# Attention's output projection and residual addition made tile by tile instead of once for four tiles

**Trace summary.** How to read it: one execution, slowest core, us unless ns; L and a number is a source line. 1 busy time by engine, 2 the same in 40 slices (tenths; PEclk the granted TensorE clock), 3 DMA queues, 4 the chain that set the end, 5 groups by cost and what they waited for, 6 DMA issues and landing times. The chain is left out here.

```text
span 1211.0 us, 23426 instructions
## 1 busy us (share of the span) xinstructions
PE 1104.9 (91%) x8014; PEld 617.1 (51%) x8014; DVE 955.0 (79%) x979; ACT 895.1 (74%) x2228; POOL 900.6 (74%) x762
## 2 busy tenths in 40 slices
PE   5899999999999885799999998998799999997995
PEld 2444545455454442456666665433466666665442
DVE  3799999999999993888888885244888888885255
ACT  2888898898989761588888888422588888888443
POOL 1699999999999973899888895001899888895601
PEclk8799999999999898999999999999999999999998
DMA  6321313223131203111001000000111001100002
GB/s 191 137 93 56 123 49 126 75 73 117 32 139 49 91 1 62 45 26 28 18 24 26 24 23 11 9 0 0 29 26 28 23 19 26 26 21 11 1 1 70
DMA packets 41727, 58.31 MB, mean 48 GB/s; under 512 B 7386, under 2 KB 28612, under 8 KB 41668
## 3 DMA queue, kind: packets, MB, share of 16 engines
q1 hardware_dynamic: 41668, 57.57, 15.9%
HBM read 40.51 MB, written 2.36 MB: 35 GB/s over the span
## 5 line engine op out<-in xcount | busy, mean ns | idle before, releaser
L1234 DVE TENSOR_TENSOR_SCAN hb<-dA,pB 128x1024 f32<-128x1024 f32 x128 | 290.6, 2282 | 14.4 <-PE pB L531 9.1
L1567 POOL TENSOR_TENSOR hb<-hb,csb 128x1024 f32<-128x1024 f32 x104 | 244.2, 2363 | 16.2 <-DVE hb L1234 16.1
L1600 POOL TENSOR_TENSOR qk<-t 128x1024 f32<-128x1024 f32 x64 | 151.2, 2362 | 110.2 <-DVE t L1353 110.2
L550 PE MATMUL pY<-hb,ident 128*128 128x512 f32 x464 | 222.0, 597 | 4.2 <-POOL hb L1565 4.1
L1112 ACT ACTIVATE P<-P,less 128x128 f32<-128x128 f32 x512 | 198.1, 392 | 1.4 <-DVE less L1374 1.4
L939 ACT ACTIVATE dA<-delta,nA 128x510 f32<-128x510 f32 x256 | 164.5, 708 | 25.7 <-DVE hb L1234 22.4
L1628 POOL TENSOR_TENSOR P<-P,rs 128x1024 f32<-128x1024 f32 x64 | 121.4, 1897 | 55.0 <-DVE rs L1389 54.8
L686 PE MATMUL pA<-wqkv,hT 128*128 128x512 f32 x256 | 128.6, 627 | 28.7 <-ACT qk_sq L1085 21.4
L550 PEld LDWEIGHTS pY<-hb,ident 128*128 128x128 f32 x464 | 84.6, 191 | 82.6 <-issue 69.8
L1623 POOL TENSOR_TENSOR qk<-qk,rn 128x1024 f32<-128x1024 f32 x64 | 121.8, 1903 | 5.0
L1225 DVE TENSOR_TENSOR pB<-du,pB 128x1024 f32<-128x1024 f32 x80 | 96.9, 1211 | 8.7 <-PE pB L534 4.3
(11 more groups left out here) (166 smaller groups left out, 2508.0 us busy)
## 6 DMA issues: line engine op xcount, KB each, us to landing
csb<-c_rows SPq DMA_DIRECT2D x64, 512.0 KB, 3.8
Vm<-V SPq DMA_DIRECT2D x64, 128.0 KB, 2.4
hT<-xT SPq DMA_DIRECT2D x64, 64.0 KB, 1.8
xin<-in_L_attn_x SPq DMA_DIRECT2D x8, 256.0 KB, 4.3
x0T<-xT SPq DMA_DIRECT2D x2, 1024.0 KB, 11.4
out<-rows SPq DMA_DIRECT2D x8, 256.0 KB, 3.6
wqkv<-in_L_ffn_wqkv SPq DMA_DIRECT2D x2, 768.0 KB
w1f<-in_L_ffn_w SPq DMA_DIRECT2D x2, 341.0 KB
```

The source lines that it names most:

```text
L550: mm = nc.tensor.matmul(pY[:, q // NG, :], ident[:], hb[HB[q]][:, k, :], start=False, stop=(q % NG == NG - 1 and k == states - 1), skip_gr ...
L1234: nc.vector.tensor_tensor_scan(hb[HB[q]][:].rearrange("p k t -> p (k t)"), dA[q % NDA][:].rearrange("p k s t -> p (k s t)"), pB[:, q % 2]. ...
L1567: nc.gpsimd.tensor_tensor(state[:], state[:], csb[:, q % NG], ALU.mult).then_inc(hc_done, 1)
L1600: nc.gpsimd.tensor_tensor(qk[j][:], t1[j % 2][:], t2[j % 2][:], ALU.add).then_inc(A["qk_rotated"], 1)
```

**Starting point.**

| what | value |
|---|---|
| time, median of 3 runs | 1214.01 us (1213.08 to 1214.91) |
| the profiled execution, its own time | 1212.8 us |
| its span | 1211.0 us |
| PE busy over the span | 1104.9 us (91%) |
| DVE, ACT, POOL busy | 955.0 (79%), 895.1 (74%), 900.6 (74%) us |
| projection, L777, all instructions | 128, median 592 ns each |
| projections, first and last start | 539.9 and 1131.4 us |
| addition, L1395, waiting for the projection | 10.1 us in 16 times |

**Reference program.**

```python
def _layer(x, wqkv, qs, ksc, wo, lg, lb, w1, b1, w2, b2):
    h = shift_token(x)                       # second half of the channels one token later
    q, k, v = jnp.split(h @ wqkv, 3, axis=-1)
    q, k, v = (to_heads(q), to_heads(k), to_heads(v))      # 8 heads of 64
    q = l2norm(q) * qs
    k = l2norm(k) * ksc
    q, k = rotary_xpos(q, k)
    o = local_attention(q, k, v)             # windows of 64, looking one window back
    x = x + o @ wo                           # 512 -> 128: the projection and addition
    h = shift_token(x)
    h = (h - h.mean(-1)) / jnp.sqrt(h.var(-1) + 1e-05) * lg + lb
    a, g = jnp.split(h @ w1 + b1, 2, axis=-1)
    return x + a * jax.nn.gelu(g) @ w2 + b2
```

**Change tried.** The projection and its addition are called once for each tile, one tile after its mixing, on a quarter of pE and oT. The projection now stands behind the q and k product in each tile's step on TensorE (ahead of the mean and the variance), the addition behind the rotation in each tile's step on VectorE. The mixing of every tile waits for the addition of the tile before it, and the semaphores projected and x_updated count tiles instead of pairs.

```diff
-        ATT_PER_LAYER |= {n: PAIRS for n in "projected x_updated".split()}
+            projected x_updated""".split()}
...
+        def first_half_tile(i, j, o=3):
+            return xT[0:64, bass.ds(2 * i + j // 2, 1), o + 128 * (j % 2):o + 128 * (j % 2) + 128]
+
+        def second_half_tile(i, j, o=4):
+            return xT[64:128, bass.ds(2 * i + j // 2, 1), o + 128 * (j % 2):o + 128 * (j % 2) + 128]
...
             def mean(l, n, vs):
-                pe.wait_ge(A["x_updated"], A0["x_updated"] + n + 1)
+                pe.wait_ge(A["x_updated"], A0["x_updated"] + XB * (n + 1))
...
                 def mix(n, j):
                     if not below(t, 1):
                         pe.wait_ge(A["o_copied"], A0["o_copied"] + t)
-                    if j == 0 and not below(n, 1):
-                        pe.wait_ge(A["x_updated"], A0["x_updated"] + n)
+                        pe.wait_ge(A["x_updated"], A0["x_updated"] + t)
...
-                def project(i):
-                    pe.wait_ge(A["o_copied"], A0["o_copied"] + XB * (i + 1))
+                def project(n, j):
+                    pe.wait_ge(A["o_copied"], A0["o_copied"] + XB * n + j + 1)
                     for c in range(HP):
-                        mm = nc.tensor.matmul(pE[:], f["wo"][:, c, :], oT[:, c, :], start=(c == 0), stop=(c == HP - 1))
+                        mm = nc.tensor.matmul(pE[:, 128 * j:128 * j + 128], f["wo"][:, c, :], oT[:, c, 128 * j:128 * j + 128],
+                                              start=(c == 0), stop=(c == HP - 1))
                     mm.then_inc(A["projected"], 1)
 
                 def step(i):
                         if at(n):
                             qk_rows(n, k)
+                        n, k = tile_at(i, j, -1)
+                        if at(n):
+                            project(n, k)
                         if at(i - 1):
                             if j == 3:
                                 variance(l, i - 1, v_before)
                             if j == 2:
                                 mean(l, i - 1, v_before)
-                            if j == 0:
-                                project(i - 1)
...
-                project(PAIRS - 1)
+                project(PAIRS - 1, XB - 1)
...
-                def add_x(n):
-                    dve.wait_ge(A["projected"], A0["projected"] + n + 1)
-                    if l == 0 and below(n, 1):
+                def add_x(n, j):
+                    dve.wait_ge(A["projected"], A0["projected"] + XB * n + j + 1)
+                    if l == 0 and j == 0 and below(n, 1):
                         dve.wait_ge(x0_saved, 32)
-                    nc.vector.tensor_tensor(first_half(n), seqs(pE[:])[0:64], first_half(n), ALU.add)
-                    nc.vector.tensor_tensor(second_half(n), seqs(pE[:])[64:128], second_half(n), ALU.add
+                    part = pE[:, 128 * j:128 * j + 128].unsqueeze(1)
+                    nc.vector.tensor_tensor(first_half_tile(n, j), part[0:64], first_half_tile(n, j), ALU.add)
+                    nc.vector.tensor_tensor(second_half_tile(n, j), part[64:128], second_half_tile(n, j), ALU.add
                                             ).then_inc(A["x_updated"], 1)
...
                         if at(n):
                             rotate(t + 5, k)
-                        if j == 0 and at(i - 1):
-                            add_x(i - 1)
+                        n, k = tile_at(i, j, -1)
+                        if at(n):
+                            add_x(n, k)
```

More of the change, by code:

```diff
@@ L225, in build @@
             length_factors inverse_length qk_rotated qk_unit qk_turned qkT_copied
-            scores masked maxima exps sums_inverse p_normalised p_turned pT_copied v_copied mixed o_copied""".split()}
-        ATT_PER_LAYER |= {n: PAIRS for n in "projected x_updated".split()}
+            scores masked maxima exps sums_inverse p_normalised p_turned pT_copied v_copied mixed o_copied
+            projected x_updated""".split()}
         LN_PER_STAGE = {n: PAIRS for n in "mean centred squared variance log_variance rstd normalised".split()}
@@ L1424, in attention @@
                 norm_out(l, PAIRS - 2)
-                return lambda: add_x(PAIRS - 1)
+                return lambda: add_x(PAIRS - 1, XB - 1)
             def feed(l, attention_add):
@@ L1483, in feed @@
                 attention_add()
-                dve.wait_ge(ATT["x_updated"], PAIRS * (l + 1))
+                dve.wait_ge(ATT["x_updated"], TILES * (l + 1))
                 norm_center(l, PAIRS - 1)
@@ L1653, in _ @@
             for n in range(PAIRS):
-                pool.wait_ge(ATT["x_updated"], PAIRS * DEPTH - PAIRS + n + 1)
+                pool.wait_ge(ATT["x_updated"], TILES * (DEPTH - 1) + XB * (n + 1))
                 if n > 0:
```

**Estimate beforehand.** The prediction took TensorE's work to bound the attention loop. Its terms, +5 of work, +9 of waiting, -7 of idle time and -3 at the layers' ends, summed to +4 us: 1217.5 us, range 1208 to 1225.

**Effect.** The edit cost 1.4% of the run time.

| | median | range | runs |
|---|---|---|---|
| before | 1214.46 us | 1213.08 to 1215.19 | 4 |
| with the change | 1230.53 us | 1230.15 to 1232.10 | 4 |

The ratio is 1.0139, with a 95% interval of 1.0124 to 1.0154: 16 us slower. The profiled execution took 1232.1 us with a span of 1230.3 us, 19.3 us more than the profiled one of before. The prediction was 1217.5 us, with 1208 to 1225 as its range.

A forecast was written before the change was run, and what follows sets the result against it.

The forecast's parts named there:

- TensorE's work sets the pace: Attention loop of both layers: TensorE, busy 31.84 of 32.70 us, bounds it; time taken from other engines counts only where TensorE waits.
- The added work: Four small projections on TensorE would take 3.72 us instead of 3.43 us: +0.3 us a period, some +5 us over 16 periods.
- The third tile's wait: Mixing waits for the addition behind VectorE's rotation, which starts 0.93 us later: about +0.7 us a period, +9 us in all.
- The idle time that comes back: TensorE's 0.9 us idle a period, mostly waiting for ScalarE, should mostly vanish: -0.5 us a period, about -7 us.
- The term for the layers' ends: Last projection of each layer takes 0.93 instead of 3.43 us, partly offset by one more small one: -1.5 us a layer, -3 us.
- The strongest case on the other side: Additions are ready in time, so the 9 us do not appear and all idle time goes: 1207 us; chance of faster 0.27.

**Why the prediction was wrong.**

The main cause: the change made the mixing of each tile wait for the addition of the tile before it, and VectorE made that addition behind the rotation. TensorE, which paces the loop, waited 22.8 us in 22 times for it, where its mixing had no such wait before. With only the addition put ahead of the rotation, and all pieces as small as in the change, these waits were gone and the kernel took 1210.2 us, 0.4% less than before, where the change took 1230.5 us.

Point by point:

- "TensorE's work sets the pace, and others count where it waits for them." Right. In a period of four tiles it was busy for 32.66 of 33.52 us before the change and for 32.80 of 34.97 us with it.
- The added work was put at +0.3 us a period and +5 us in all. It was +0.13 us: four small projections took 3.56 us, the old one 3.43 us. The price was read from eight transposes (0.93 us), and eight passes of real products took 0.89 us. That is about +2 us over the 16 periods.
- The third tile's wait was put at +0.7 us and +9 us in all: its rotation starts behind the mean's product, and the addition behind the rotation. It was 0.87 us in eight periods and 0.74 in four, 9.9 us in 12 waits. Mechanism and size were right. The part of the mean's product is read from the timeline, where VectorE idled 1.91 us for it and then worked without a gap to the end of the addition; no run moved it.
- The idle time that comes back was put at -0.5 us a period. All 0.87 us of it went. Right in kind, too small.
- **The step that failed is the added wait's count: the sum had it in the third tile alone.** The first tile had one too, 1.29 us a period and 12.9 us in ten periods. There the norm's last step stands ahead of the rotation on VectorE. It took 0.75 to 0.80 us in the kernel before, but it reads two tensors from SBUF, and in the changed order GpSimd's 1.90 us multiplication started some 0.3 us ahead of it. The step took 2.12 to 2.28 us. With the norm step moved behind the addition the kernel took 1218.6 us; with the step left in place, but made a sum over one tensor that leaves out the two multiplications, it took 0.69 us beside the same multiplication of GpSimd and the kernel 1217.8 us. Both took away these ten waits and left the other 12. That the step is long because it meets GpSimd is shown by this; that its second input from SBUF is the reason, and not the kind of operation, is not shown by a run. The Trainium skill, page "SBUF — State Buffer", section "Who interferes with whom", states that a VectorE instruction with two SBUF inputs contends with a GpSimd instruction that reads SBUF, that the port pair they share is an exclusive lock, and that the order of issue decides who blocks. The traces agree, in both directions: 2.15 instead of 0.75 us for VectorE where GpSimd was first, 0.67 instead of 0.22 us for GpSimd's small multiplication where VectorE was first.
- **The term for the layers' ends had the wrong sign:** -1.5 us a layer, and it was +2.0. The last projection did shrink, from 3.54 to 0.99 us (778.14 to 779.13), and the stretch from the last mixing to the feed-forward's first product of its second matrix with it, by 1.4 us (8.02 to 6.65). But the sum took one more small projection ahead of it, and two stand between the last three mixings, each behind a wait of 0.67 us for ScalarE's copy of the tile just mixed. Where they ran at full granted clock, these stretches took 0.1 us (5.97 after 5.85) and 1.6 us (8.13 after 6.50) more than before the change, so that +0.4 us a layer is left. The other 1.6 us are the clock's. In the changed kernel the stretch from the third of the last four mixings to the fourth took 9.80 us in the first layer, with a clock of 0.64 on the mean from 769.0 to 773.0, and 8.13 us in the second, at full clock. From the second mixing to the third it is the other way round: 5.97 us at full clock, 7.54 us with 0.61 from 1134.0 to 1138.0. The pieces are the same in both layers, as the timeline of TensorE shows for the projection and the product behind it, first at the low, then at the full clock:

```profile
768.34 1.97 PE L782 MATMUL pE<-oT,wof 128*128 128x128 f32 x8 [0.67 <-ACT oT L1125]
770.11 1.92 PE L680 MATMUL pV<-lsq,ones_mean 128*128 128x512 f32 x2
...
1140.85 1.16 PE L782 MATMUL pE<-oT,wof 128*128 128x128 f32 x8 [0.67 <-ACT oT L1125]
1141.84 1.02 PE L680 MATMUL pV<-lsq,ones_mean 128*128 128x512 f32 x2
```

The kernel before had a low stretch too, from the second mixing to the third (5.85 us in both layers), but it cost nothing that shows: with the small pieces in the old order the same stretch ran at full clock and took 6.17 and 5.86 us, as the third mixing waited for ScalarE. There is one trace of each kernel, so whether the low clock falls on the same places in every execution is open.

What was forecast was +4 us: +5 of work, +9 of the third tile's wait, -7 of idle time, -3 at the ends. What was found is +16 us between the medians and +19.3 us between the profiled executions (1212.8 us before, at the low end of its runs, and 1232.1 us with the change, at the high end). The 19.3 us are made up like this: +2.16 of waits, +0.15 of work and -0.87 of idle time make +1.44 us in each of ten periods, 14.4 us; the ends add 4.0 us; the last 0.9 us were there at the start of the attention (first product at 474.1 instead of 473.2 us), ahead of anything that the change touches.

The strongest case on the other side had the additions ready in time and all idle time gone, with 1207 us. In the order that was forecast it did not happen. With the additions put ahead of the rotation it did in the loop, where TensorE was busy for 32.87 of 32.90 us, and the kernel took 1210.2 us; its layers' ends still took 31.0 and 29.6 us instead of 27.7, partly at a low clock.

**What to carry to other kernels.**

Splitting a piece of work so that each part can run earlier also multiplies the hand-overs of its buffer. For each of them, ask what stands ahead of the answering step in the other engine's fixed order, tile by tile, as here in the first and the third tile but not in the other two. Put the step that frees the paced engine's buffer ahead of long work that nobody waits for yet.

Here an operation of VectorE with two inputs from SBUF had no fixed price beside a busy GpSimd: 0.75 or 2.15 us. When a change shifts engines against each other, look in the trace for which of the two starts first, by how much, and what stands behind the one that would lose.

**What the runs showed of the hardware that was not expected.**

- A shift of 0.7 to 0.8 us between two engines turned who waits for whom. With VectorE's step 0.2 us ahead of GpSimd's small multiplication, the step took 0.80 us and the small multiplication 0.67 instead of 0.22 us. With the step 0.6 us behind the small one, and so 0.3 us behind the long one that follows, the step took 2.15 us. The loss stood in all ten periods, with the same order of the two engines in each.
- Float32 products of 128 columns with new weights each cost hardly more per column than those of 512: eight instructions in 0.89 us against two in 0.86 us (a mean's product, 627.67 to 628.53).
- The same work at a layer's end ran at a different granted clock when it moved by a few microseconds: before, the low stretch (mean 0.64) fell on 4.8 us of which TensorE was idle for 1.1 us; with the change, a low stretch of the same mean fell on 4.0 us in which it was busy all the time. In the second layer of the changed kernel the low stretch came before the third of the last four mixings, in the first layer behind it. The row of the first layer:

```profile
769.00:773.00 4.00, 4.00 (x12) 2.40 (x11) 0.58 (x2) 0.69 (x1) 0.00 (x0) 0.64 0.02 4
```
